# First attention's small products on four quarters of the array, and wider filter streams

**Profiler page.** How to read it: one execution, slowest core, us unless ns; L and a number is a source line. 1 busy time by engine, 2 the same in 40 slices (tenths; PEclk the granted TensorE clock), 3 DMA queues, 4 the chain that set the end, 5 groups by cost and what they waited for, 6 DMA issues and landing times. The chain is left out here.

```text
span 1484.2 us, 33968 instructions
## 1 busy us (share of the span) xinstructions
PE 1193.3 (80%) x12415; PEld 829.7 (56%) x12415; DVE 1039.1 (70%) x4876; ACT 804.2 (54%) x1499; POOL 468.4 (32%) x672
## 2 busy tenths in 40 slices
PE   1878999999996396659586788988888888888855
PEld 0456666666664342213473466766666666676633
DVE  1488666666668687979665986969696969684226
ACT  1455555556553157959444444666666666655441
POOL 0122233232322100000005533446464646453260
PEclk9999999999998599879896656879788878777876
DMA  7000000000000530000000720200010101000000
GB/s 196 26 15 25 15 25 16 15 27 14 27 15 1 69 45 0 0 0 0 1 11 6 93 39 2 56 2 20 2 27 2 27 2 33 3 10 8 16 27 6
DMA packets 66867, 34.22 MB, mean 23 GB/s; under 512 B 38635, under 2 KB 62645, under 8 KB 66709
## 3 DMA queue, kind: packets, MB, share of 16 engines
q1 hardware_dynamic: 66708, 32.14, 10.5%
HBM read 23.55 MB, written 8.59 MB: 22 GB/s over the span
## 5 line engine op out<-in xcount | busy, mean ns | idle before, releaser
L2016 DVE MATCH_REPLACE8 sa_rest<-sa_m,sa_rest 128x64 f32<-128x64 f32 x768 | 150.4, 209 | 0.0
L834 DVE TENSOR_TENSOR at_sd<-at_s,at_mk 128x512 f32<-128x512 f32 x64 | 44.2, 690 | 122.2 <-PE at_s L684 121.9
L783 POOL TENSOR_TENSOR at_pr<-at_sd,at_sm 128x512 f32<-128x512 f32 x64 | 67.1, 1049 | 181.8 <-DVE at_sm L845 181.8
L2014 DVE MAX8 sa_m<-sa_rest 128x8 f32<-128x64 f32 x768 | 106.0, 210 | 0.4
L1787 POOL TENSOR_TENSOR sa_rest<-sa_so,sa_rest 128x512 f32<-128x512 f32 x32 | 40.6, 1269 | 189.4 <-ACT sa_rest L1651 100.6
L1544 PE MATMUL sa_ring<-sa_xc,mix_tb 64*64 64x8 f32 x4096 | 89.5, 224 | 9.5 <-issue 9.5
L752 ACT COPY at_pts<-at_pt 128x512 f32<-128x512 f32 x64 | 37.5, 586 | 105.9 <-PE at_pt L692 105.8
L1544 PEld LDWEIGHTS sa_ring<-sa_xc,mix_tb 64*64 64x64 f32 x4096 | 87.1, 175 | 13.8 <-issue 12.1
L1566 PE MATMUL sa_d<-g_w,sa_hid 128*128 128x128 f32 x512 | 73.7, 312 | 18.6 <-DVE sa_xq L1913 16.1
L684 PEld LDWEIGHTS at_s<-at_kt,at_qt 64*64 64x64 f32 x2048 | 65.5, 136 | 37.8 <-ACT at_vq L666 11.7
L1566 PEld LDWEIGHTS sa_d<-g_w,sa_hid 128*128 128x128 f32 x512 | 71.5, 226 | 26.5 <-issue 21.3
(11 more groups left out here) (305 smaller groups left out, 3181.3 us busy)
## 6 DMA issues: line engine op xcount, KB each, us to landing
at_mk<-mask_rows SPq DMA_DIRECT2D x16, 256.0 KB, 3.8
skewed_taps<-g_taps_sb SPq DMA_DIRECT2D x1, 4096.0 KB, 32.4
mix_tb<-skewed_taps SPq DMA_DIRECT2D x16, 256.0 KB, 6.9
out<-g_x SPq DMA_DIRECT2D x16, 256.0 KB, 2.6
at_ctxn<-in_ctx SPq DMA_DIRECT2D x16, 192.0 KB, 2.7
sa_ctxn<-in_ctx SPq DMA_DIRECT2D x16, 192.0 KB
g_x<-in_x SPq DMA_DIRECT2D x2, 512.0 KB, 6.1
mix_wgu<-in_L_ffn_gate_up_proj SPq DMA_DIRECT2D x1, 1024.0 KB
```

The costliest lines, as they stand in the source:

```text
L783: pool.tensor_tensor(pr[:, t % 2, :, :], sd[:, n % DEEP, :, :], sm[:, n % DEEP, :].unsqueeze(2).to_broadcast([P, 8, SEQ]), ALU.mult).then_ ...
L2014: last = dve.max(m8[:, par, k, k8, :], src[:, k, :])
L2016: last = dve.match_replace(r[:, k, :], m8[:, par, k, k8, :], src[:, k, :], GONE)
```

**Old kernel.**

| What | Before |
|---|---|
| time, median of 3 (lowest, highest) | 1481.48 us (1481.24, 1484.86) |
| time of the profiled execution | 1486.08 us |
| its span | 1484.2 us |
| PE busy | 1193.3 us (80%) |
| weight loads (PEld) busy | 829.7 us (56%) |
| DVE busy | 1039.1 us (70%) |
| ACT busy | 804.2 us (54%) |
| POOL busy | 468.4 us (32%) |
| 200 to 560 us (mostly first attention) | PE 319.3, DVE 253.6, ACT 182.3 us busy, granted clock 0.94 |
| 840 to 1440 us (second attention) | PE 514.0, DVE 425.8, ACT 342.2 us busy, granted clock 0.78 |

**Computes.**

```python
x = x + L0_xattn(layernorm(x), ctx, mask)     # 8 heads of 64
x = x + L0_ffn(layernorm(x))                  # quantised, with global maxima
x = x + L1_xattn(layernorm(x), ctx, masks)    # top-32 attention, s4d filter, mlp
x = x + L1_ffn(layernorm(x))                  # 8 experts, for the first 256 tokens

# L0_xattn
sim = einsum('bihd,bjhd->bhij', q, k) * scale
attn = softmax(where(mask, sim, max_neg))
out = einsum('bhij,bjhd->bihd', attn, v) @ W_o + b_o
# in L1_xattn: a causal filter of 64 taps for each of the 128 channels
y = irfft(rfft(x, 2 * L) * Kf)[:L] + x * D_skip
```

**Modification.** In the first attention the scores of the two sequences go to swapped halves, so that the products alternate over all four 64x64 quarters of the array, with the outputs of upper and lower rows in two PSUM banks; the mask is loaded in the matching order. The turn is no longer four 128x128 transposes but sixteen 64x64 products with the identity. Scores, turned probabilities and attended values each have a tile of two banks. The projection gives up its own bank and becomes a user of the ring, which has two banks instead of three; ScalarE empties it, and VectorE adds the result from SBUF. The order in a tile becomes attend (of the tile before), scores, turn, front; sums and probabilities are made a tile earlier. In the second attention a filter product streams the columns of four channels through one channel's block; of its 32 output columns the first 8 stay, the others are overwritten by the following products.

```diff
-        mk = m.sb("mk", (P, 2, QN))
+        mk = m.sb("mk", (P, 2, QT, 2, SEQ))
...
-        ct = m.sb("ct", (P, 2, PAIRS0, P))
+        ct = m.sb("ct", (P, PAIRS0, P))
+        og = m.sb("og", (P, 2, QN))
...
-        ring = [m.ps(f"ring{i}") for i in range(3)]
-        sp_ = m.ps("s")
-        ptp = m.ps("pt")
-        cp = [m.ps(f"c{i}") for i in range(2)]
-        op = m.ps("o")
+        ring = [m.ps(f"ring{i}") for i in range(2)]
+        sp_, ptp, cp = (m.ps(n, (P, 2 * 512)) for n in ("s", "pt", "c"))
...
+            out = ("out", (t - 1) % QT, q if t > 0 else q - 1)
             if t < 2:
-                return [("keys" if t == 0 else "queries", i, q + 1) for i in range(4)]
+                name = "keys" if t == 0 else "queries"
+                return [(name, 0, q + 1), (name, 1, q + 1), out, (name, 2, q + 1), (name, 3, q + 1)]
             if t == 2:
-                return [("values", i, q + 1) for i in range(3)]
-            return [("values", 3, q + 1), ("next", 0, q - 1), ("context", 0, q + 2), ("norm", 0, q + 2)]
+                return [("values", 0, q + 1), ("values", 1, q + 1), out, ("values", 2, q + 1)]
+            return [("values", 3, q + 1), ("context", 0, q + 2), out, ("norm", 0, q + 2), ("next", 0, q - 1)]
...
-                sp.dma_start(mk[:, u, :], at_quad(mask_src, q)[0:1, :].to_broadcast([P, QN])).then_inc(ctx_in[u], 16)
+                rows = at_quad(mask_src, q)[0:1, :].rearrange("m (t b s) -> m t b s", t=QT, b=2)
+                sp.dma_start(mk[0:SEQ, u, :, :, :], rows.to_broadcast([SEQ, QT, 2, SEQ])).then_inc(ctx_in[u], 16)
+                for b in range(2):
+                    sp.dma_start(mk[SEQ:P, u, :, b, :],
+                                 rows[:, :, 1 - b, :].to_broadcast([SEQ, QT, SEQ])).then_inc(ctx_in[u], 16)
...
-                slot = ring[n % 3]
+                slot = ring[n % 2]
...
-                wait(pe, ring_evac, n - 2)
+                wait(pe, ring_evac, n - 1)
+                if name == "out":
+                    pe.wait_ge(c_evac, QT * q + k + 1)
+                    for p in range(PAIRS0):
+                        last = pe.matmul(slot[:, 0:D], ct[:, p, :], s4.wo[:, p, :],
+                                         start=(p == 0), stop=(p == PAIRS0 - 1))
...
+                elif name == "out":
+                    if k == 0:
+                        wait(act, x_added, q - 1)
+                    ins = act.copy(og[:, u, k * D:k * D + D], slot[:, 0:D])
...
-                for b in range(2):
-                    tok = slice(t * P + b * SEQ, t * P + b * SEQ + SEQ)
-                    for p in range(PAIRS0):
-                        c0 = (2 * p + b) * SEQ
+                for p in range(PAIRS0):
+                    for y in range(2):
                         for half in range(2):
-                            r = slice(half * DH0, half * DH0 + DH0)
-                            last = pe.matmul(sp_[r, c0:c0 + SEQ], qt[r, u, p, tok], kt[r, u, p, tok],
+                            r, to = slice(half * DH0, half * DH0 + DH0), slice(y * SEQ, y * SEQ + SEQ)
+                            tok = slice(t * P + (half ^ y) * SEQ, t * P + (half ^ y) * SEQ + SEQ)
+                            c0 = half * 512 + p * SEQ
+                            last = pe.matmul(sp_[to, c0:c0 + SEQ], qt[r, u, p, tok], kt[r, u, p, tok],
...
-                for p in range(4):
-                    last = pe.transpose(ptp[:, p * P:p * P + P],
-                                        pr[:, t % 2, 2 * p:2 * p + 2, :].rearrange("p a s -> p (a s)"), g.ident[:, :])
+                for p in range(PAIRS0):
+                    for b in range(2):
+                        for y in range(2):
+                            r = slice(y * SEQ, y * SEQ + SEQ)
+                            c0 = y * 512 + p * SEQ
+                            last = pe.matmul(ptp[b * SEQ:b * SEQ + SEQ, c0:c0 + SEQ], pr[r, n % 2, 2 * p + (y ^ b), :],
+                                             g.ident[r, r], start=True, stop=True)
...
-                wait(pe, c_evac, 2 * n)
+                wait(pe, c_evac, n)
...
-                            h = 2 * p + half
-                            last = pe.matmul(cp[b][half * DH0:half * DH0 + DH0, p * SEQ:p * SEQ + SEQ],
-                                             vq[r, u, t, h * DH0:h * DH0 + DH0],
-                                             pts[r, t % 2, h * SEQ:h * SEQ + SEQ], start=True, stop=True)
+                            r, h, y = slice(b * SEQ, b * SEQ + SEQ), 2 * p + half, half ^ b
+                            c0 = b * 512 + p * SEQ
+                            last = pe.matmul(cp[half * DH0:half * DH0 + DH0, c0:c0 + SEQ],
+                                             vq[r, q % 2, t, h * DH0:h * DH0 + DH0],
+                                             pts[r, n % 2, (y * PAIRS0 + p) * SEQ:(y * PAIRS0 + p) * SEQ + SEQ],
+                                             start=True, stop=True)
...
-            def project(n, q, t):
-                pe.wait_ge(c_evac, 2 * n + 2)
-                if t == 0:
-                    wait(pe, x_added, q)
-                for p in range(PAIRS0):
-                    last = pe.matmul(op[:, t * P:t * P + P], ct[:, t % 2, p, :], s4.wo[:, p, :],
-                                     start=(p == 0), stop=(p == PAIRS0 - 1))
-                last.then_inc(o_ready, 1)
...
+            for n in range(TILES):
+                attend(n - 1)
+                scores(n + AHEAD)
+                turn(n)
+                front_pe(pe, front_of(*divmod(n, QT)))
+            attend(TILES - 1)
+            front_pe(pe, [("out", 3, QUADS - 1), ("next", 0, QUADS - 1)])
...
+            def keep_attended(n):
+                if n < 0:
+                    return
+                act.wait_ge(c_ready, n + 1)
+                act.copy(ct[:, :, :].rearrange("p a (b s) -> p b a s", b=2),
+                         halves(cp).rearrange("p b (a s) -> p b a s", s=SEQ)).then_inc(c_evac, 1)
...
+            exps(0)
+            for n in range(TILES):
+                exps(n + 1)
+                keep_attended(n - 1)
+                act.wait_ge(pt_ready, n + 1)
+                act.copy(pts[:, n % 2, :].rearrange("p (y x) -> p y x", y=2), halves(ptp)).then_inc(pt_evac, 1)
+                if n == s4.ACT_TILE:
+                    s4.table_functions(act)
+                front_act(act, front_of(*divmod(n, QT)))
...
+                probs(QT * q + 1)
+                if q < QUADS - 2:
+                    rstd(j + 1, u)
+                probs(QT * q + 2)
+                if q > 0:
+                    next_rstds(j + u - 1, 1 - u)
+                probs(QT * q + 3)
+                add_bias(q)
+                probs(QT * q + 4)
...
-                src = sp_[:, :].rearrange("p (a b s) -> p a b s", b=2, s=SEQ)
-                mask = mk[:, u, t * P:t * P + P].rearrange("p (b s) -> p b s", s=SEQ).unsqueeze(1)
+                src = halves(sp_).rearrange("p h (a s) -> p a h s", s=SEQ)
+                mask = mk[:, u, t, :, :].unsqueeze(1)
                 x, top = sd[:, n % DEEP, :, :], mx[:, n % DEEP, :]
-                dve.tensor_tensor(x.rearrange("p (a b) s -> p a b s", b=2), src, mask.to_broadcast([P, PAIRS0, 2, SEQ]),
+                dve.tensor_tensor(x.rearrange("p (a h) s -> p a h s", h=2), src, mask.to_broadcast([P, PAIRS0, 2, SEQ]),
...
-                dve.tensor_tensor(xs, xs, op[:, :], ALU.add).then_inc(x_added, 1)
+                dve.tensor_tensor(xs, xs, og[:, q % 2, :], ALU.add).then_inc(x_added, 1)
...
-                    sums(n)
+                    sums(n + 1)
...
+    WIDE = 4
...
-                            last = pe.matmul(to[w, k * n:k * n + n], v.tb[r, ch, :], xc[r, tiles, ch],
+                            more = slice(ch, ch + min(WIDE, D // 4 - k))
+                            cols = xc[r, tiles, more].rearrange("p t c -> p c t")
+                            last = pe.matmul(to[w, k * n:k * n + n * (more.stop - ch)], v.tb[r, ch, :], cols,
```

More of the change, by code:

```diff
@@ L544, in attention0 @@
         c_ready, c_evac = m.sem("c_ready"), m.sem("c_evac")
-        o_ready, x_added = m.sem("o_ready"), m.sem("x_added")
+        x_added = m.sem("x_added")
         next_stats, next_rstd, next_ready, peaked = (
@@ L568, in attention0, with halves @@
         pts = m.sb("pts", (P, 2, 4 * P))
-        ring = [m.ps(f"ring{i}") for i in range(3)]
-        sp_ = m.ps("s")
-        ptp = m.ps("pt")
-        cp = [m.ps(f"c{i}") for i in range(2)]
-        op = m.ps("o")
+        ring = [m.ps(f"ring{i}") for i in range(2)]
+        sp_, ptp, cp = (m.ps(n, (P, 2 * 512)) for n in ("s", "pt", "c"))
         block = stack.enter_context(nc.Block())
         def front_of(q, t):
+            out = ("out", (t - 1) % QT, q if t > 0 else q - 1)
             if t < 2:
-                return [("keys" if t == 0 else "queries", i, q + 1) for i in range(4)]
+                name = "keys" if t == 0 else "queries"
```

(118 more changed lines are left out.)

**After the run.** Faster: a run takes 3.1% less time than it did.

The changed kernel takes 1436.37 us (median of 4, 1432.94 to 1442.45) against 1481.36 us before: 0.9694 of it, 95% interval 0.9664 to 0.9724, so 45 us less. The span of the profiled execution, the longest of the four, is 1440.7 us. Three stretches tell where the time came from: from the first scores to the first product after the first attention, from there to the first scores of the second attention, and from there to the end. The columns are length, busy time of PE, PEld, DVE, ACT and POOL, granted clock, DMA share, GB/s.

What follows compares the result with a forecast made beforehand. TensorE was taken to bound the kernel in both places that change. From 1481 us, 38 in the first attention and 48 in the second were subtracted, giving 1395 us, with 1355 to 1440 in 8 cases of 10.

Steps and rivals of the forecast that it cites:

- its second half: Second attention: wide filter products hold the clock, 4.5 us in each of 16 pieces, 72 us, 48 after VectorE's share.
- 38 in the first attention: First attention: 21 us from the products in 64 tiles plus 17 us of waiting, together 38 us less.
- The turn: First attention: it becomes 16 products, recorded as 32, and grows from 0.49 us to 0.62 a tile.
- The waits: First attention: of TensorE's 35.5 us of waiting for the probabilities, 17 credited, since two ring banks can make new waits.
- 21 were forecast from the products: First attention: scores gain 0.46 us, the turn grows, net 0.33 us a tile, 21 us in 64 tiles.
- The clock: Second attention's filter: streaming 32 columns instead of 8 fills the array and is expected to hold the full clock.
- The step that failed: Second attention's filter: at the held clock a piece of 256 recorded products takes 3.2 us instead of about 5.2.
- 2.5 us were forecast for each of 16: Second attention, after each filter piece: what follows in five microseconds takes 2.5 at the held clock.
- take back a third of the whole: Second attention: VectorE's selection, off the path only while TensorE is slow, cuts the gain from 72 us to 48.

**Why the prediction's range held and its second half missed.**

The forecast was 1395 us, 86 less, of which 38 in the first attention and 48 in the second. Measured were 45 less, inside the range of 1355 to 1440 us but within 4 us of its slow end: about 34 to 40 in the first attention and about 10 in the second.

**The main cause of the gain**, its largest single part, is the first attention's scores on four quarters of the array. Before, their 32 recorded products used two quarters and started in pairs, each pair 59 ns after the one before; now four start within some 20 ns, and the next four 59 ns after the first of them. One quarter is no quicker than it was, there are twice as many at work. The scores' start lies 0.52 us ahead of the turn's instead of 1.08. With the scores alone put back on two quarters and all else changed, the first attention took 445.2 us instead of 421.7, 23.5 of its 40.2 us, and the kernel 0.9811 of the time before instead of 0.9694, about 17 of the 45 us. In the three profiles that have all of the first attention's change it took 421.5 to 426.1 us, so the difference is clear of what one profile varies. The other 16.7 us belong to the turn, the order, the earlier probabilities and the ring together. The Trainium skill, page "TensorEngine Tiling (Array Packing)", section "Key Properties", says that tiles of the array operate independently, so that different tiles can load weights and multiply in parallel. The trace agrees, by the 59 ns that stayed while four products start in them instead of two.

**The turn**, the transposition of the probabilities, was forecast to grow from 0.49 to 0.62 us; it grew to 0.57. Unforeseen: its 64x64 products need not wait for the scores to leave the array. With the scores on two quarters the turn's first products start before the last three scores, so scores and turn took 1.51 us there, not the 1.08 + 0.57 that one after the other would give. The attended values also lost 0.10 us a tile (0.62 to 0.52 between their start and the next group's).

**The waits**: of 35.5 us in which TensorE waited for the probabilities 17 were credited. That wait fell to 5.7 us, but new waits came (16.1 us of the projection for ScalarE, 8.1 us of the scores for VectorE), and TensorE's idle time in the stage fell only from 56.7 to 51.3 us, by 5. Its busy time fell by 35 (405.2 to 370.4), where 21 were forecast from the products. So the stage's forecast of 38 us against 40.2 came right by luck, by two errors that cancel: the products gave more, the waits less.

**The clock** was forecast to hold in the second attention's filter with 32 columns, and it did. The filter runs in 16 pieces of 256 recorded products. In the changed kernel 12 pieces began at the full clock, and all 12 kept it; with 8 columns none of 13 did, with 16 columns 4 of 14. This part of the mechanism was right, though 4 pieces began at the half clock and stayed there, and the gain was counted for all 16.

**The step that failed** is the price put on the held clock: a piece of 256 products at 12.5 ns, 3.2 us instead of 5.2, and half of what follows. The 12.5 ns came from a row that counts 80 products in a microsecond, but such a count takes in products that began before it: only 68 start there, and at the half clock 36 where the row says 49. With 8 columns the products stand 14.5 ns apart at the full clock, with 16 columns 14.4, with 32 columns 17.3, which makes 4.4 us a piece and not 3.2; and every piece at the held clock has a pause of about 1 us, as most that began at the full clock had before. So a piece at the held clock takes 5.7 us on the mean, one at half the clock 7.0. Over all 16 that is 97.0 us, against 99.0 before: 2 us saved where 32 were forecast.

After the piece, 2.5 us were forecast for each of 16, and VectorE was to take back a third of the whole. The products that the held clock did shorten there, the film's, lost 13 us of starts in all (98.1 to 85.2, distances between starts added up, without idle time); the MLP's lost about 1 (148.6 to 147.4 us busy). VectorE's work, 492.5 us in either kernel, stayed, and at one and the same piece it waits for the filter about as long (7.89 us after, 8.24 before). TensorE's busy time in the last stretch fell by 15.5 us, but its idle time rose from 124.2 to 133.5 us. So some 72 us less at the half clock (322.6 to 250.5 us in that stretch, read from the clock's records) shortened it by 6.2 us. That profile is the low end: with 32 columns the stretch took 672.4 to 685.3 us in four profiles (677.7 on the mean), with 8 columns 685.5 and 691.5 (688.5). With the wide streams (32 columns) alone in the kernel before, the half clock fell by 99 us and the stretch by 13.6, and the kernel by 8.7 us to 1471.8; with 8 columns put back in the changed kernel it took 1446.1 us, 10 more. The 48 us of the forecast were worth about 10.

**What to carry to other kernels.**

Count how many quarters of the array small products keep busy: here products on one quarter followed 59 ns apart, with two quarters at work and with four, and a group over four took half the time of one over two (0.52 us against 1.08). Read a pace from starts: the count of a stretch takes in what began before it (80 counted, 68 started). Price a stream widened for the clock's sake by whole pieces, from first start to last, pauses included, and ask which wait ends last afterwards: time at the half clock is no measure of what its end brings (72 us less of it brought 6.2). A test of concurrency by order alone may fail: with the scores' products only reordered, two quarters first and then the other two, products overtook one another, and scores and turn took 1.34 us, between 1.09 on four quarters and 1.51 on two.

**What the runs showed of the hardware that was not expected.**

The pauses in the filter's pieces, holes of about 1 us in which no product starts, go with packets of instructions. In the trace of the changed kernel 13 distances between neighbouring products of one piece are over 0.2 us, 1.07 us on the mean; ahead of each one, by 0.95 to 1.8 us, exactly one packet of the instruction queue starts (16 KB, about 1.1 us of transfer), and it is the same for all 11 holes before. A piece has 512 recorded instructions of TensorE (products and weight loads), in 4.4 us at the full clock without the hole. No other engine is named at these holes: their releaser is "issue". That the array waits for its instructions there is read from this agreement and is not shown: no run took the loading away, each of these 24 packets had landed when the last product ahead of the hole started, and the four pieces at the half clock had 7 such packets and no hole. The queue's row of the page, after:

```profile
q8 instruction: 110, 1.80, 0.5%
```

and before:

```profile
q8 instruction: 96, 1.57, 0.4%
```

The 14 packets more go with 3584 more recorded instructions of TensorE, the turn's 2048 recorded products in place of 256 with as many weight loads.
